# Four conv pieces moved to the idle pair of banks, the rows of two images moved, conv and z pieces interleaved

### What is the reference?

```python
xz = x @ in_w.T                              # 32 -> 2 x 64
xc, z = jnp.split(xz, 2, axis=-1)
xc = silu(conv1d(xc, 4 taps, causal) + conv_b)
dt, Bm, Cm = jnp.split(xc @ x_w.T, [2, 18], axis=-1)
dt = softplus(dt @ dt_w.T + dt_b)
A = -jnp.exp(A_log)                          # 64 x 16 states
dA, dBx = jnp.exp(dt[..., None] * A), dt[..., None] * Bm[:, :, None, :] * xc[..., None]
h = dA_t * h + dBx_t                         # step by step, 576 steps
y = jnp.einsum('bds,bs->bd', h, C_t) + xc * D
return (y * silu(z)) @ out_w.T               # forwards plus backwards
```

### Which lines change?

The first four conv pieces (those of images 4 to 7) are made at tiles 0, 2, 4 and 6 in `Y_PAIR`, whose first sum waits until ScalarE has taken them out. The rows of images one and two, counted from zero, move to earlier tiles (v from 4 and 15 to 3 and 12, bc from 11 and 18 to 7 and 16), with their stores and the softplus of image one. The other eight conv pieces and the twelve z pieces share one set of tiles and alternate. The Silu of images 4 to 7 moves from tile 31 to tile 15.

```diff
@@ -279,20 +279,21 @@
 
         POOL_TILES = [n for n in range(NTILES) if n % DS in POOL_U]
         DVE_TILES = [n for n in range(NTILES) if n % DS not in POOL_U]
-        V_AT = [None, 4, 15] + [(b - 2) * DS + V_AFTER for b in range(3, B)]
-        BC_AT = [None, 11, 18] + [(b - 2) * DS + BC_AFTER for b in range(3, B)]
-        CONV_AT = [2, 8, 21, 24, 66, 72, 82, 88, 130, 136, 146, 152]
-        Z_AT = [34, 40, 50, 56, 98, 104, 114, 120, 162, 168, 178, 184]
-        XC_SILU_AT = {31: 1, 95: 2, 159: 3}
+        V_AT = [None, 3, 12] + [(b - 2) * DS + V_AFTER for b in range(3, B)]
+        BC_AT = [None, 7, 16] + [(b - 2) * DS + BC_AFTER for b in range(3, B)]
+        CONV_EARLY = {0: 0, 2: 1, 4: 2, 6: 3}
+        CONV_AT = {34: 4, 56: 5, 72: 6, 82: 7, 98: 8, 120: 9, 136: 10, 146: 11}
+        Z_AT = {24: 0, 40: 1, 50: 2, 66: 3, 88: 4, 104: 5, 114: 6, 130: 7, 152: 8, 162: 9, 178: 10, 194: 11}
+        XC_SILU_AT = {15: 1, 95: 2, 159: 3}
         Z_SILU_AT = {79: 1, 143: 2, 207: 3}
         AT_TILE = {n: [("tile", n)] for n in range(NTILES)}
         for b in range(1, B):
             AT_TILE[V_AT[b]].insert(0, ("v", b))
             AT_TILE[BC_AT[b]].insert(0, ("bc", b))
-        for i, n in enumerate(Z_AT):
-            AT_TILE[n].insert(0, ("z", i))
-        for i, n in enumerate(CONV_AT):
-            AT_TILE[n].insert(0, ("conv", i))
+        for kind, where in (("z", Z_AT), ("conv", CONV_AT)):
+            for n, i in where.items():
+                AT_TILE[n].insert(0, (kind, i))
+        PIECE_AT = {user: n for n in range(NTILES) for user in AT_TILE[n]}
         USERS = [user for n in range(NTILES) for user in AT_TILE[n]]
 
         def released(user):
@@ -302,9 +303,7 @@
                 return i + 1
             if i == 0 and kind in ("v", "bc"):
                 return {"v": -3, "bc": -2}[kind]
-            if kind == "bc":
-                return BC_AT[i] + 2.0
-            return {"v": V_AT, "z": Z_AT, "conv": CONV_AT}[kind][i] - 0.7
+            return PIECE_AT[user] + (2.0 if kind == "bc" else -0.7)
 
         HELD, PLACES, OWNER_AHEAD = [("v", 0), ("bc", 0), None], {}, {}
         for user in USERS:
@@ -556,9 +555,9 @@
                     load_b(m)
                 if n >= 0 and n % 2 == 0:
                     load_c(n // 2)
-                if n == 10:
+                if n == 6:
                     store_rows(1)
-                if n == 17:
+                if n == 15:
                     store_rows(2)
                 if n >= DS and n % DS == DS - 1 and n // DS + 2 < B:
                     store_rows(n // DS + 2)
@@ -790,11 +789,13 @@
                 if m in POOL_TILES:
                     decay(m)
                 if m in Z_AT:
-                    z_piece_out(Z_AT.index(m), place_of(("z", Z_AT.index(m))))
+                    z_piece_out(Z_AT[m], place_of(("z", Z_AT[m])))
                 if m in CONV_AT:
-                    conv_piece_out(CONV_AT.index(m), place_of(("conv", CONV_AT.index(m))))
-                if 5 <= m < 9:
-                    softplus(1, m - 5)
+                    conv_piece_out(CONV_AT[m], place_of(("conv", CONV_AT[m])))
+                if m in CONV_EARLY:
+                    conv_piece_out(CONV_EARLY[m], Y_PAIR)
+                if 3 <= m < 7:
+                    softplus(1, m - 3)
                 if m >= DS and m // DS + 1 < B and 4 <= m % DS < 8:
                     softplus(m // DS + 1, m % DS - 4)
                 if m in XC_SILU_AT:
@@ -1367,7 +1368,9 @@
             def add_state(n):
                 b, s = n // DS, n % DS
                 if s == 0:
-                    if b >= 1:
+                    if b == 0:
+                        pe.wait_ge(xc_out, 2 + len(CONV_EARLY))
+                    else:
                         pe.wait_ge(gated_y, b)
                     pair_matmul(Y_PAIR, DDIAG, XC, b * L, stop=False)
                 pe.wait_ge(weighted, n // 2 + 1)
@@ -1378,8 +1381,8 @@
                 m = n + AHEAD
                 adds = [n // DS * DS + s for s in ADDS[n % DS] if n >= 0 and 0 <= n // DS * DS + s < NTILES]
                 if m in CONV_AT:
-                    wait_place(pe, ("conv", CONV_AT.index(m)))
-                    conv_part(CONV_AT.index(m), place_of(("conv", CONV_AT.index(m))))
+                    wait_place(pe, ("conv", CONV_AT[m]))
+                    conv_part(CONV_AT[m], place_of(("conv", CONV_AT[m])))
                 if m in V_AT:
                     wait_place(pe, ("v", V_AT.index(m)))
                     wait_xc(pe, V_AT.index(m))
@@ -1388,10 +1391,13 @@
                     wait_place(pe, ("bc", BC_AT.index(m)))
                     bc_rows(BC_AT.index(m), place_of(("bc", BC_AT.index(m))))
                 if m in Z_AT:
-                    wait_place(pe, ("z", Z_AT.index(m)))
-                    z_part(Z_AT.index(m), place_of(("z", Z_AT.index(m))))
+                    wait_place(pe, ("z", Z_AT[m]))
+                    z_part(Z_AT[m], place_of(("z", Z_AT[m])))
                 if m in DVE_TILES and not late(m):
                     spread_b(m)
+                if m in CONV_EARLY:
+                    pe.wait_ge(xc_out, 2 + CONV_EARLY[m])
+                    conv_part(CONV_EARLY[m], Y_PAIR)
                 for s in adds:
                     add_state(s)
                 if m in DVE_TILES and late(m):
```

### What did one profiled run look like?

One profiled execution on the slowest core, in us unless ns is written; L12 is line 12 of the kernel. 1 busy time (PEld: TensorE's weight loads), 2 busy tenths in 40 slices (PEclk: granted clock), 3 DMA queues, 4 the chain that ended last, 5 costly groups with the idle time before them and its releaser, 6 DMA issues. The chain is left out here.

```text
span 766.5 us, 14111 instructions
## 1 busy us (share of the span) xinstructions
PE 656.9 (86%) x5598; PEld 404.1 (53%) x5598; DVE 625.5 (82%) x678; ACT 393.1 (51%) x617; POOL 465.5 (61%) x229
## 2 busy tenths in 40 slices
PE   7899779977699898998998999988988887796795
PEld 4797436654255554565555555655555544452242
DVE  3366984333968999999999999999999999968764
ACT  3132236656647765567776657675657654312000
POOL 2000000000379999999999999999999999950000
PEclk9999999988689999999999999999999999997577
DMA  9400000000669998788787787787877987810001
GB/s 356 205 3 3 2 2 1 1 1 2 161 152 231 242 227 208 197 200 203 189 213 201 200 213 191 201 200 197 221 203 194 224 203 189 211 49 1 2 19 45
DMA packets 35491, 110.45 MB, mean 144 GB/s; under 512 B 6816, under 2 KB 8992, under 8 KB 35040
## 3 DMA queue, kind: packets, MB, share of 16 engines
q1 hardware_dynamic: 35200, 108.71, 54.3%
q0 software_dynamic: 224, 0.83, 0.3%
HBM read 105.97 MB, written 3.54 MB: 143 GB/s over the span
## 5 line engine op out<-in xcount | busy, mean ns | idle before, releaser
L608 POOL TENSOR_TENSOR ring<-ring,big 128x1152 f32<-128x1152 f32 x74 | 194.0, 2631 | 7.8 <-DVE ring L1020 5.4
L194 PE MATMUL banks<-ring,main_params 128*128 128x288 f32 x592 | 175.1, 423 | 0.6 <-POOL ring L608 0.6
L601 POOL TENSOR_TENSOR ring<-big 128x576 f32<-128x576 f32 x37 | 52.2, 1412 | 200.5 <-DMA big<-bc_rows 200.5
L1007 DVE TENSOR_TENSOR banks<-banks,big 128x576 f32<-128x576 f32 x192 | 140.8, 746 | 16.5 <-PE banks L1364 16.1
L608 POOL TENSOR_TENSOR big<-big 128x1152 f32<-128x1152 f32 x54 | 141.7, 2632 | 5.2 <-DVE big L1020 4.6
L194 PE MATMUL banks<-big,main_params 128*128 128x288 f32 x496 | 143.0, 420 | 0.5 <-DVE ring L1014 0.3
L194 PEld LDWEIGHTS banks<-ring,main_params 128*128 128x128 f32 x592 | 104.7, 191 | 37.9 <-issue 6.3
L1363 PE MATMUL banks<-big,selectors 96*128 96x512 bf16 x192 | 70.4, 385 | 40.6 <-DVE ring L1020 19.6
L194 PEld LDWEIGHTS banks<-big,main_params 128*128 128x128 f32 x496 | 87.9, 190 | 31.5 <-issue 5.2
L773 ACT ACTIVATE big<-big,small 128x576 f32<-128x576 f32 x116 | 87.7, 764 | 9.6 <-DVE ring L1020 4.3
L1020 DVE TENSOR_TENSOR_SCAN ring<-big,banks 128x576 f32<-128x576 f32 x67 | 88.8, 1342 | 1.6
(11 more groups left out here) (192 smaller groups left out, 949.5 us busy)
## 6 DMA issues: line engine op xcount, KB each, us to landing
big<-bc_rows SPq DMA_DIRECT2D x256, 288.0 KB, 4.5
big<-bc_rows SPq DMA_DIRECT2D x128, 144.0 KB, 4.4
big<-toeplitz_in SPq DMA_DIRECT2D x1, 3584.0 KB, 24.8
big<-toeplitz_in SPq DMA_DIRECT2D x1, 2560.0 KB, 15.7
bc_rows<-big SPq DMA_DIRECT2D x16, 144.0 KB, 2.5
big<-toeplitz_in SPq DMA_DIRECT2D x1, 1536.0 KB, 10.4
residual<-x_in SPq DMA_DIRECT2D x2, 576.0 KB, 5.9
out<-big SPq DMA_DIRECT2D x16, 72.0 KB, 1.8
```

Source lines behind the costliest of these rows:

```text
L194: last = nc.tensor.matmul(PS[rows, 2 * p + a, 0:HALF], lhsT, rhs[:, bass.ds(at + a * HALF, HALF)], start=start, stop=stop, skip_group_chec ...
L601: nc.gpsimd.tensor_tensor(SLOT[n % SLOTS], BT[m % 3], DTX[n // DS % 2], ALU.mult).then_inc(u_pool, 1)
L608: nc.gpsimd.tensor_tensor(slots, slots, CT[k % 5], ALU.mult).then_inc(weighted, 1)
L1007: nc.vector.tensor_tensor(u, u, DTX[n // DS % 2], ALU.mult).then_inc(u_dve, 1)
```

### How fast was the old version?

| | before |
|---|---|
| median of three runs | 769.25 us |
| profiled execution, its time and span | 768.34 us, 766.5 us |
| PE (TensorE) busy | 656.9 us, 86% |
| DVE (VectorE) busy | 625.5 us, 82% |
| POOL (GpSimd) busy | 465.5 us, 61% |
| ACT (ScalarE) busy | 393.1 us, 51% |
| mean granted TensorE clock | 0.948 |

### What did the forecast say?

VectorE was taken to set the pace in the loop, GpSimd nearly as full. Gains of about 3 + 2 + 0.5 = 5.5 us, less some 0.5 us for the Silu, made 5 us: 764.0 us, range 759.5 to 769.5 us.

### Faster or slower?

The edit hardly moved the run time (+0.43%).

The changed kernel takes 772.45 us (median of 20 runs) against 768.22 us for the kernel before (20 runs). The ratio is 1.0043, with a 95% interval from 1.0029 to 1.0057.

A forecast was written before the change was run, and what follows sets the result against it.

The forecast's parts named there:

- The step that failed: Ahead of tile 8: TensorE no longer idles, so the clock comes back near 203 us and stays.
- 3 us sooner: Start of tile 8: some 3 us earlier than before, counted as 3 us of gain.
- VectorE sets the pace: In the loop: VectorE runs tile after tile without a gap and, where it stops, waits for TensorE's row spreads.
- The sentence on the other side: Ahead of tile 8: clock at half until about 217 us, pieces of 4.10 us; about 772 us (slower by over 0.5%: 0.08).
- The waits near tile 1 and tiles 4 and 5: New VectorE waits from the early pieces: about 2 us at tile 1, 1 to 2 us more around tiles 4 and 5.
- The waits of 1.83 and 1.22 us at tiles 21 and 24: VectorE's waits at conv pieces and the rows of image two: should mostly go, a gain of 2 us.
- the Silu at tile 15, priced at 0.5 us: ScalarE's Silu at tile 15: delays decays, a cost of some 0.5 us.
- The alternation: Later conv pieces, no longer two to an image: may save 1 us in all, half of it counted.

### Why was the prediction wrong?

**Where the loss sits.** The changed kernel took 772.45 us against 768.22 us, where 764.0 us and a range of 759.5 to 769.5 us had been given. Of the 12.80 us, 10.77 us were waits for spreads on TensorE; the other 2.03 us came through ScalarE, whose copy of the fourth piece waited for TensorE and held up a decay behind it.

**How the parts share it.** Lengths of the loop, from one profiled execution each:

| kernel | loop |
|---|---|
| before | 488.67 us |
| early conv pieces alone | 488.19 us |
| early pieces, earlier rows, alternation; Silu at tile 31 | 491.33 us |
| the whole change (Silu at tile 15) | 493.55 us |

The early pieces about pay for themselves: 3.30 us more ahead of tile 8, 3.33 us less behind it. Added to them, the earlier rows with the alternation take 3.14 us more, and the Silu at tile 15 takes 2.22 us more. With the alternation the waits at the eight later conv pieces are 6.48 us in all, as they were without, so the 3.14 us are put down to the rows, by argument and not by a run with the alternation alone: those of B and C of image one now stand ahead of tile 8, where they take 2.29 us at half clock, and the dt rows come a tile sooner. 0.97 us of the 3.14 is rather the clock, which fell a little later in the execution with the pieces alone (first wait of 2.87 instead of 3.84 us). Two other pairs of traces give the rows 3.15 us ahead of tile 8 (earlier rows with the conv pieces in their old places, 9.74 us, against the kernel before, 6.59 us) and 1.60 us (the whole change, 12.80 us, against the change with the rows put back, 11.20 us). The medians go the same way (768.22 before; 766.1, 770.03 and 772.45 us in the order of the table), but only the last is clear of noise against the kernel before. The early pieces alone and the whole change are clear of each other (ratios to the kernel before of 0.9962 to 1.0005 and 1.0029 to 1.0057), so what was moved beside the pieces did make the kernel slower.

The single shares are less sure. With the rows put back and the Silu left at tile 15, VectorE waited 1.60 us less ahead of tile 8, but 3.95 us instead of 1.94 us between there and 260 us, and the loop was 494.06 us, no shorter than the 493.55 us of the whole change: what the rows cost depends on where the Silu stands. With the earlier rows and the alternation, but the conv pieces and the Silu in their old places, the median was 767.93 us, the same as before the change, though the traced loop was 2.55 us longer (what lay ahead of and behind that loop was 2.95 us shorter).

**The step that failed.** The prediction said that TensorE would no longer idle ahead of tile 8, so the clock would come back near 203 us and stay, and tile 8 would start 3 us sooner. TensorE did idle for only 0.83 us there, but the clock did not come back. TensorE was busy for 9.00 of 9.00 us from 196 to 205 us and 6.00 of 6.00 from 214 to 220, at a clock of 0.50 in both; it rose only at 222 us, and tile 8 started at 223.66 instead of 216.74 us (0.59 us of this is the loop's later start). I had read the idle time of 4 us ahead of the old conv piece as the reason for the slow clock, and took work in that gap as its cure. In the trace before, the clock had indeed come up to 1.00 at 202.5 us and fallen again in that gap. But it had not come up during conv work: the first piece, 4.10 us without a break, ran at 0.50 to its end, and the rise followed the 128 by 128 matmuls of the dt rows (2.27 us from 200.17 us). Filling the gap with conv pieces did not bring the clock back; so the 3 us sooner were 6.92 us later.

The page "TensorE: Matmul & The Clock Gate" of the Trainium skill, Part 1, says that "the default state is throttled, and activity releases the throttle". This trace does not agree for the stretch of the conv pieces, where TensorE was busy for 9.00 of 9.00 us (196 to 205 us) and stayed at 0.50, and the measurement decides. It agrees for the 128 by 128 matmuls that ran from 218.25 us on: there the clock rose at 222 us.

**What was right.** VectorE sets the pace: waits up by 4.82 us, loop up by 4.88 us. The sentence on the other side named this course, a clock at half to about 217 us with four pieces of 4.10 us and the rows of image one ahead of tile 8, and gave 772 us for it; the mistake was to give it little weight (slower by over 0.5%: 0.08). That 772 us is so near is partly luck: the clock stayed low until 222 us, and 2.22 us of the longer loop came from the Silu, which that sentence did not hold.

**What was mis-sized.**
- The waits near tile 1 and tiles 4 and 5 were put at 2 us and 1 to 2 us; they were 3.84 and 3.05 + 2.62 us. The first had been put at 2 us for the half clock, but 2.07 us is what it took with the clock kept at 1.00; the others were 0.67 and 0.93 us there.
- The earlier rows of image one had no term of their own in the sum; the traces give them 1.60 to 3.15 us, with the doubt said above.
- The waits of 1.83 and 1.22 us at tiles 21 and 24 were to go mostly, for 2 us. They do go, but the Silu at tile 15, priced at 0.5 us, makes new ones: the loop is 2.22 us shorter with the Silu back at tile 31. I had counted only the delayed decays, not the rows of image two that wait behind it on ScalarE, nor TensorE's wait for those.
- The alternation was to save 0.5 us; it saved nothing. A conv piece at tile 2 of an image (counted from zero) costs VectorE 0.5 us and at tile 8 1.1 us, whether or not another is in the same image.

**What stays open.** The shares come from one traced execution each. Why the clock stays low under the conv pieces is not shown. The kernel before, with idle matmuls in the same waits ahead of the loop and 18 more in its gap of 4 us, took 763.69 us, but its clock fell to 0.50 at 199 us all the same; so how the two kernels compare at the full clock is open. The changed kernel's own 20 runs fall into two groups, 768.73 to 769.97 us at mean clocks of 0.949 to 0.953 and 771.88 to 775.13 us at 0.939 to 0.948; the traced one is of the second. Whether the groups differ at the loop's start or after the loop can't be seen from the untraced runs. The dt rows and the B and C rows were not parted from each other.

### What carries over to other kernels?

Before moving work to "free" banks, ask what stands behind it on the engine that does it, and price it at the clock that the rows show there: four pieces that cost 2.2 us each in mid-loop cost 4.1 us each at the loop's start. A busy engine is no proof of a full clock; read the granted clock beside the kind of matmul that ran. When several edits go together, price each one's place in every in-order queue: here the one that was to bring the gain broke even, and what was moved beside it made the loss.

### What did the runs show of the hardware that was not expected?

- The 32 by 64 conv matmuls and the little between them kept TensorE busy for 23.17 of 24 us from 196 to 220 us, and the granted clock stayed at 0.50. It rose while 128 by 128 matmuls ran: those from 218.25 us on in the changed kernel (at 222.2 us), those from 212.42 us on in the kernel before (at 216.1 us), those from 216.87 us on with the early pieces alone (at 220.3 us). Not every such group did it: the 2.29 us of them from 205.37 us in the changed kernel left the clock at 0.50, while in the kernel before it rose right behind 2.27 us of them, at 202.5 us. Once at 1.00 it stayed there through the early conv pieces when idle 128 by 128 matmuls stood among them. The kind of matmul and the place of the idle time were not tried one by one, so what decides is left open.
- The stretch after the loop, with the same instructions in all kernels here, took 79.4 to 80.8 us in the traces where its mean clock was 0.80 to 0.83 and 82.0 to 83.0 us where it was 0.72 to 0.75. That is up to 3 us beside a change of 4.2 us in the medians, so the parts were compared by the length of the loop and not by the span.
